# Layer norms spread over three units, first sums by half spans, and scores with all 128 rows of the array

**Trace summary.** The page is one execution under the profiler, slowest core; times in us unless marked ns, Lnnn a source line. Parts: engine busy times, 40 slices in busy tenths (PEclk is TensorE's granted clock), DMA queues, the critical chain, the costliest instruction groups (busy, mean ns, idle before and its releaser), DMA issues.

```text
span 3089.6 us, 44320 instructions; the slowest of 8 cores (3077.0 to 3089.6 us)
## 1 busy us (share of the span) xinstructions
PE 2957.5 (96%) x15968; PEld 1254.9 (41%) x15968; DVE 1466.2 (47%) x2417; ACT 1430.6 (46%) x1973; POOL 291.3 (9%) x307
## 2 busy tenths in 40 slices
PE   6899999999999999999999999998999999999999
PEld 2434433334443444444444443433344444444444
DVE  6555564673454343333335556547533333333333
ACT  5689897542232222222218989974322222222221
POOL 3223221000000000000012322200000000000000
PEclk8999999999999999999999999999999999999999
DMA  4778767202212210010071110011011001001002
GB/s 121 96 103 96 97 82 123 69 1 96 82 42 82 69 69 28 31 52 28 28 213 37 15 15 14 11 42 55 13 43 55 28 28 55 28 28 49 34 28 109
DMA packets 41556, 177.29 MB, mean 57 GB/s; under 512 B 4418, under 2 KB 4548, under 8 KB 35396
## 3 DMA queue, kind: packets, MB, share of 16 engines
q0 software_dynamic: 8560, 49.55, 12.9%
q1 hardware_dynamic: 32788, 124.90, 11.6%
HBM read 206.16 MB, written 53.48 MB: 84 GB/s over the span
## 4 chain that ended last, share of the span: by engine, by line
PE 87%; DVE 5%; issue 3%; ACT 3%; DMA 1%; POOL 0%; DVEq 0%; SPq 0%; POOLq 0%; ACTq 0%
PE psA L594 37%; PE psF L594 18%; PE psF L393 8%; PE psA L481 8%; PE psS L454 6%; PE psF L399 4%; PE psF L427 3%; PE psS L503 3%; DMA stg<-xt 1%; PE psF L518 1%; DVE ln L890 1%; DVE stg L790 1%; DVE xbuf L927 1%; ACT L628 0%; DVE ln L794 0%
## 5 line engine op out<-in xcount | busy, mean ns | idle before, releaser
L594 PE MATMUL psA<-hT,wff 128*128 128x512 bf16 x5472 | 1262.1, 381 | 2.2 <-DVE xbuf L927 2.2
L677 ACT ACTIVATE hT<-psS 128x2048 bf16<-128x2048 f32 x256 | 480.6, 1877 | 1284.6 <-PE psS L503 1284.5
L927 DVE TENSOR_TENSOR xbuf<-xbuf,psA 128x512 f32<-128x512 f32 x684 | 469.4, 687 | 719.5 <-PE psA L594 719.5
L594 PEld LDWEIGHTS psA<-hT,wff 128*128 128x128 bf16 x5472 | 523.6, 98 | 654.5 <-issue 54.8
L659 ACT ACTIVATE pt<-psS,bias 128x512 bf16<-128x512 f32 (+3 forms) x1280 | 713.3, 630 | 123.6 <-PE psS L454 109.8
L594 PE MATMUL psF<-hT,wff 128*128 128x512 bf16 x2720 | 646.2, 381 | 0.6 <-DVE xbuf L927 0.6
L927 DVE TENSOR_TENSOR xbuf<-xbuf,psF 128x512 f32<-128x512 f32 x340 | 233.6, 687 | 389.5 <-PE psF L594 389.5
L594 PEld LDWEIGHTS psF<-hT,wff 128*128 128x128 bf16 x2720 | 259.8, 98 | 322.9 <-issue 23.9
L481 PE MATMUL psA<-pt,vs 128*128 128x512 bf16 (+3 forms) x1280 | 336.2, 353 | 19.1 <-DVE pt L852 10.7
L454 PE MATMUL psS<-qs,ks 64*128 64x512 bf16 (+3 forms) x1280 | 232.9, 359 | 11.2 <-ACT pt L659 5.9
L865 DVE RECIPROCAL dt<-dt 128x128 f32<-128x128 f32 x256 | 231.6, 930 | 9.4 <-ACT dt L670 8.8
(11 more groups left out here) (79 smaller groups left out, 1197.8 us busy)
## 6 DMA issues: line engine op xcount, KB each, us to landing
wff<-wcpb SPq DMA_DIRECT2D x32, 2048.0 KB, 7.9
wcpb<-wcp POOLq DMA_DIRECT2D x16, 2048.0 KB, 22.0
xbuf<-xt SPq DMA_DIRECT2D x16, 1024.0 KB, 14.5
stg<-xt SPq DMA_DIRECT2D x64, 256.0 KB, 4.1
y<-xbuf SPq DMA_DIRECT2D x64, 256.0 KB, 2.5
wk<-wqkv POOLq DMA_DIRECT2D x16, 256.0 KB, 6.0
wq<-wqkv POOLq DMA_DIRECT2D x16, 256.0 KB, 5.6
wv<-wqkv POOLq DMA_DIRECT2D x16, 256.0 KB, 4.5
```

What stands on the lines that cost most here:

```text
L594: mm = pe.matmul(cbank(u * NCH + ec), wff_of(s, g)[:, 1024 * ec + 128 * f:1024 * ec + 128 * f + 128], hT[u % 2][:, 512 * f:512 * f + 512], ...
L677: act.activation(hT[u % 2][:, 2048 * h:2048 * h + 2048], psS[:], AF.Gelu).then_inc(gelu, 1)
L927: dve.tensor_add(xx, xx, cbank(u * NCH + ec)).then_inc(c_add, 1)
```

**Old kernel.**

| what | value |
|---|---|
| time, median of 3 (lowest, highest) | 3087.86 us (3085.12, 3089.82) |
| time of the profiled execution | 3091.13 us |
| span of the profiled execution, slowest core | 3089.6 us |
| TensorE (PE) busy | 2957.5 us, 96% |
| VectorE (DVE) busy | 1466.2 us, 47% |
| ScalarE (ACT) busy | 1430.6 us, 46% |
| GpSimd (POOL) busy | 291.3 us, 9% |
| PE, DVE, ACT busy in the first 100 us | 63.17, 56.22, 48.65 us |
| PE, DVE, ACT busy from 350 to 550 us (attention) | 188.51, 109.96, 170.45 us of 200 |
| score matmuls (L454), 64 rows | 232.9 us in 1280 |
| Q eviction on DVE (L804), each | 0.69 us at 395.69 and 402.04 us |

**Task.**

```python
x = x + attention(layernorm(x))          # 16 heads of 64, causal
x = x + feed_forward(layernorm(x))

# attention, per head
logits = q @ k.T / sqrt(64);  probs = softmax(where(qpos >= mpos, logits, -inf))
out = einsum('BSHK,EHK->BSE', probs @ v, w_o)

# feed-forward: 4 heads x 64 rails of width 16, each rail widened to 64
y = einsum('btri,hrij->bthrj', x.reshape(b, t, 64, 16), rail_maker)
z = einsum('bthrj,hrkj->bthrk', y, rail_up_proj)
out = gelu(z.reshape(b, t, -1)) @ w_cproj.T     # w_cproj: 1024 x 16384
```

**Change tried.** The scores' matmuls take all 128 partitions. A second tile `kb` is added: `ks` holds head 0's rows of K and zeros in the other 64, `kb` holds head 1's rows and zeros in the other 64. Each K unit is evicted in two halves, ScalarE for `ks` and VectorE for `kb`, GpSimd adds the two before it squares, and the zeros are written once for each sequence. At the start, means are summed from the float32 input by half spans, without casts; VectorE only works on norms there, ScalarE evicts Q and V0 and both halves of K, and V1 to V3 move into the first pair's steps. In the feed-forward stage, the sums, the variance and the normalised output of one norm are spread over three units instead of two. Left out below: declarations, and waits on the new semaphores.

```diff
     if s == 0:
         before = []
-        names = ["K0", "Q0", "V0", "K1", "Q1", "V1", "K2", "Q2", "V2", "K3", "Q3", "NK0", "NQ0", "V3", "NX0"]
+        names = ["K0", "Q0", "V0", "K1", "Q1", "K2", "Q2", "K3", "Q3", "NK0", "NQ0", "NX0"]
         for nm in names:
...
         us = pair_units(s, p + 1)
         if s == 0 and p == 0:
-            us = us + [("RL", 0, 0, i) for i in range(8)]
+            us = [("V", 0, 0, i) for i in range(1, 4)] + us + [("RL", 0, 0, i) for i in range(8)]
         items = [(u, j) for u in us for j in range(UNIT_MM[u[0]])]
...
     behind += [("M", s, 1, 1)] + [("O", s, 3, ec) for ec in range(4, 8)] + [("E", s, 1, 1)]
     return before, by_step, behind
+SUMS_BEFORE = {
+    ("K", 0): [(k, sp, h) for sp in range(2) for h in range(2) for k in "ME"],
+    ("Q", 0): [("M", 2, 0), ("E", 2, 0), ("M", 2, 1), ("E", 2, 1), ("M", 3, 0)],
+    ("V", 0): [("E", 3, 0), ("M", 3, 1), ("E", 3, 1)],
+}
 PLAN = [plan(0), plan(1)]
...
                 if uid >= 2:
                     pe.wait_ge(f_out[uid % 2], uid // 2)
+                if u in K_BEFORE:
+                    wait_k_second(pe, K_BEFORE[u])
                 if kind in ("K", "Q", "V"):
...
                 wait_unit_out(pe, ("K", s, p, 3))
                 wait_unit_out(pe, ("Q", s, p, 3))
+                wait_k_second(pe, ("K", s, p, 3))
+                if p == 0:
+                    pe.wait_ge(zero_set, 4 * (s + 1))
             if it >= 2:
...
                 mm = pe.matmul(
                     psS[:, (T % 2) * 1024 + 512 * hh + 512 - w:(T % 2) * 1024 + 512 * hh + 512],
-                    ks[sl][64 * hh:64 * hh + 64, 128 * kt:128 * kt + 128],
-                    qs[sl][64 * hh:64 * hh + 64, 512 * b + 512 - w:512 * b + 512],
+                    (ks, kb)[hh][sl][:, 128 * kt:128 * kt + 128],
+                    qs[sl][:, 512 * b + 512 - w:512 * b + 512],
                     start=True, stop=True)
...
             bi = (s * NPAIR + p) * 4 + b
             sl = slot(s, p)
-            if t == 0:
+            if s == 0 and p == 0:
+                if kt == 4 * b:
+                    wait_unit_out(pe, ("V", s, p, b))
+            elif t == 0:
                 wait_unit_out(pe, ("V", s, p, 3))
                 wait_unit_out(pe, ("V", s, p, 2))
-                if it == 0:
-                    pe.wait_ge(ones_set, 2 * (s + 1))
+            if it == 0:
+                pe.wait_ge(ones_set, 2 * (s + 1))
             if kt == 0 and bi > 0:
...
                                start=(c == 0), stop=(c == 7))
             mm.then_inc(l_mm, 1)
-        def first_sums(sp):
-            if sp >= 2:
+        def first_sums(kind, sp, h):
+            if kind == "M":
+                pe.wait_ge(x_in[2 * sp + h], 16)
+            elif sp >= 2 and h == 0:
                 pe.wait_ge(n_var, sp - 1)
-            for c in range(NCH):
-                pe.wait_ge(n_cast, NCH * sp + c + 1)
-                mm = pe.matmul(n_mean_bank(sp), onesm[:], nxc[sp % 2][:, 512 * c:512 * c + 512],
-                               start=(c == 0), stop=(c == 7))
-                if c == 7:
-                    mm.then_inc(n_mean, 1)
-                pe.wait_ge(n_sq, NCH * sp + c + 1)
-                mm = pe.matmul(n_sqr_bank(sp), onesm[:], nsq[sp % 2][:, 512 * c:512 * c + 512],
-                               start=(c == 0), stop=(c == 7))
-            mm.then_inc(n_sqr, 1)
+            for c in range(4 * h, 4 * h + 4):
+                if kind == "M":
+                    mm = pe.matmul(n_mean_bank(sp), onesf[:],
+                                   xbuf[:, c * 2048 + sp * 512:c * 2048 + sp * 512 + 512],
+                                   start=(c == 0), stop=(c == 7))
+                else:
+                    if c % 2 == 0:
+                        pe.wait_ge(n_sq, NCH * sp + c + 2)
+                    mm = pe.matmul(n_sqr_bank(sp), onesm[:], nsq[sp % 2][:, 512 * c:512 * c + 512],
+                                   start=(c == 0), stop=(c == 7))
+            if h == 1:
+                mm.then_inc(n_mean if kind == "M" else n_sqr, 1)
         pe.wait_ge(consts_in, 80)
...
                 pe.wait_ge(l_var, 6)
             else:
-                first_sums(0)
+                pe.wait_ge(onesf_set, 1)
             for u in before:
-                if s == 0 and u[0] == "K" and u[3] < 3:
-                    first_sums(u[3] + 1)
+                if s == 0:
+                    for kind, sp, h in SUMS_BEFORE.get((u[0], u[3]), []):
+                        first_sums(kind, sp, h)
                 for j in range(UNIT_MM[u[0]]):
...
                     pe.wait_ge(wff_in[(slot(s, 7) + g) % 2], 16 * (8 * s + g // 2 + 1))
                 for ec in range(NCH):
-                    if ec == 2 and u - 1 in FF_NORMS[s]:
+                    if ec == 0 and u - 1 in FF_NORMS[s]:
+                        norm_sum(FF_NORMS[s][u - 1], False)
+                    if ec == 5 and u - 1 in FF_NORMS[s]:
                         norm_sum(FF_NORMS[s][u - 1], True)
                     if ec == 4 and u + 1 < NU:
                         rail(s, u + 1, 0)
                     if ec == 6 and u + 1 < NU:
                         rail(s, u + 1, 1)
-                    if ec == 7 and u in FF_NORMS[s]:
-                        norm_sum(FF_NORMS[s][u], False)
                     n = (s * NU + u) * NCH + ec
...
             if kind == "K":
                 wait_unit_mm(act, u)
-                act.copy(ks[slot(s, p)][:, 512 * i:512 * i + 512], fbank(uid)).then_inc(f_out[uid % 2], 1)
+                act.copy(ks[slot(s, p)][0:64, 512 * i:512 * i + 512], fbank(uid)[0:64, :]).then_inc(f_out[uid % 2], 1)
+                if s == 0 and p == 0:
+                    act.copy(kb[slot(s, p)][64:128, 512 * i:512 * i + 512], fbank(uid)[64:128, :]).then_inc(kb_ev, 1)
             elif kind == "M":
...
             act.wait_ge(n_log, sp + 1)
             act.activation(nrs[sp % 2][:], nrs[sp % 2][:], AF.Exp, scale=-0.5).then_inc(n_rs, 1)
+        def first_q_out(i):
+            u = ("Q", 0, 0, i)
+            wait_unit_mm(act, u)
+            act.copy(qs[slot(0, 0)][:, 512 * i:512 * i + 512], fbank(UID[u])).then_inc(f_out[UID[u] % 2], 1)
+        def first_v_out():
+            u = ("V", 0, 0, 0)
+            wait_unit_mm(act, u)
+            vv = vs[slot(0, 0)][:, 0:1024].rearrange("p (t c) -> p t c", c=256)
+            pv = fbank(UID[u]).rearrange("p (t c) -> p t c", c=128)
+            act.copy(vv[:, :, 0:64], pv[:, :, 0:64])
+            act.copy(vv[:, :, 192:256], pv[:, :, 64:128]).then_inc(f_out[UID[u] % 2], 1)
         act.wait_ge(crow_set, 1)
         act.copy(crow[:, 1:2], crow[:, 0:1])
-        first_casts(0, 0)
-        first_casts(0, 1)
-        first_mean(0)
-        for sp in range(4):
-            if sp < 3:
-                first_casts(sp + 1, 0)
+        for sp in range(2):
+            first_squares(sp, 0)
+            first_squares(sp, 1)
+            first_mean(sp)
             first_rstd(sp)
-            if sp < 3:
-                first_casts(sp + 1, 1)
-                first_mean(sp + 1)
-            unit(("K", 0, 0, sp))
+        unit(("K", 0, 0, 0))
+        first_squares(2, 0)
+        first_squares(2, 1)
+        first_mean(2)
+        first_rstd(2)
+        first_squares(3, 0)
+        first_q_out(0)
+        first_squares(3, 1)
+        first_mean(3)
+        first_rstd(3)
+        first_v_out()
+        for i in range(1, 4):
+            unit(("K", 0, 0, i))
+            first_q_out(i)
         for s in range(2):
...
             for u in range(NU):
                 if u - 1 in FF_NORMS[s]:
-                    rstd(FF_NORMS[s][u - 1])
+                    mean_out(FF_NORMS[s][u - 1], lbank, l_mean)
                 if u in FF_NORMS[s] and FF_NORMS[s][u][1] == 1:
                     for c in range(NCH):
                         cast(FF_NORMS[s][u], c)
                 if u + 1 < NU:
                     gelus(s, u + 1, 0)
                     gelus(s, u + 1, 1)
-                if u in FF_NORMS[s]:
-                    mean_out(FF_NORMS[s][u], lbank, l_mean)
+                if u - 1 in FF_NORMS[s]:
+                    rstd(FF_NORMS[s][u - 1])
     def vector(dve):
...
             out = f_out[uid % 2]
             n = s * NPAIR + p
-            if kind == "Q":
+            if kind == "K":
+                wait_unit_mm(dve, u)
+                dve.tensor_copy(kb[slot(s, p)][64:128, 512 * i:512 * i + 512], ps[64:128, :]).then_inc(kb_ev, 1)
+            elif kind == "Q":
                 wait_unit_mm(dve, u)
...
                                   nrs[sp % 2][:], ALU.mult).then_inc(n_mul, 1)
         dve.memset(crow[:, 0:1], 1e-5).then_inc(crow_set, 1)
+        dve.memset(onesf[:], 1.0 / 1024.0).then_inc(onesf_set, 1)
         dve.wait_ge(consts_in, 80)
-        first_norm(0)
+        def zeros():
+            for i in range(2):
+                dve.memset(ks[i][64:128, :], 0.0).then_inc(zero_set, 1)
+                dve.memset(kb[i][0:64, :], 0.0).then_inc(zero_set, 1)
```

(68 more changed lines are left out.)

**Forecast.** TensorE was taken to bound the kernel nearly everywhere, busy 96% of the span. Gains of 12 + 10 + 8 less 9 made 21 us, so 3067 us was predicted, 8 times in 10 between 3046 and 3086.

**After the run.** The edit hardly moved the run time (-0.36%).

The changed kernel takes 3078.73 us, the kernel before it 3089.0 us in the same runs: a ratio of 0.9964, with a 95% interval of 0.995 to 0.9978. By that ratio it is 11 us, about half of the 21 us that were forecast. Now and then an execution of either kernel is slowed as a whole, with a lower clock on one die or both; ratios here leave such executions out.

A forecast was written before the change was run, and what follows sets the result against it.

The forecast's parts named there:

- Scores: Attention score matmuls: full-array narrow pairs save 0.29 us per query block, 19 us over 64 blocks; 12 us counted after waits.
- The price: Attention and zeros: 60 K copies of 0.69 us on VectorE, plus zeros written before the second sequence; 9 us lost.
- way to the other side: Attention: each K copy holds up a PSUM bank or mask throughout, 41 us; gains 20, time 3109 us; slower given 0.10.
- Norms of the feed-forward stage: Feed-forward stage: a third unit of slack removes waits for the last GELU and for staged casts; 10 us gained.
- The two waits that the forecast named: Feed-forward norms: waits for the last GELU, 17.0 us, and for staged casts in the mean sum, 7.1 us.
- The start: Before first scores: V3 off the chain (3.48 us), VectorE norms without evictions; three V units return in pair 0; 8 us net.

**Why the prediction came out right, and what was wrong inside it.**

The time lies in the range, and it was faster as forecast, but by luck: two errors of 23 and 32 us nearly cancel. The main cause of the measured gain is the norms' new placing: with the scores part undone, the kernel with the norms' and the start's part alone took 3049.38 us, 38 us less than before, and 33 us of that by stages are the feed-forward norms'. The scores part, forecast as the largest gain, costs 29 us of that.

**Scores, forecast to gain 12 us.** The forecast summed 19 us that narrow pairs of score matmuls save on TensorE's stream, and counted 12. Its reading of the rows held for each width: without waits a 128-wide pair takes 0.11 us against 0.26, and a 512-wide one 0.432 against 0.418. But it put the 512-wide pairs at nothing, and there are 448 of them, which lose 0.014 us each; the stream became shorter by 5.8 us a sequence, not by the 9 that were summed. The step from there to the end failed too, that these microseconds stand on the path. With K's second tile in place, going back to half the array lengthened the attentions only from 493.1 to 496.0 us and from 477.0 to 478.0. Without any of the second tile's costs the full array shortened them by 3.3 and 2.5 us, and the clock may have a share in the first of them, for TensorE's time at half clock (1.2 instead of 2.4 GHz) fell there from 20.3 to 11.0 us. In the short steps TensorE waits more: 16 of 32 pairs of 128 columns were held up in the second attention, against 9 before.

**The price, forecast as 9 us.** This is the step that was wrong: "every K unit now also needs a VectorE copy like Q's", with the remark "VectorE is 55% busy there", taken as if the idle 45% would hold most of it. Cutting that copy from 695 to 228 ns took 26 us of work from VectorE in the two attention stages and 23 us from their length. VectorE was busy 56% of the second attention before (260 of 467 us, core 6) and 61% after, but what it does there stands in one queue: in the trace after, a copy of 0.69 us and a reciprocal of 0.95 us stand in front of a mask, and the value matmul that needs it waits 0.68 us. The waits for masks in the second attention went from 16.0 us to 3.4 with the short copy (one core). The prediction's way to the other side had each copy holding up a mask, or a PSUM bank, for its whole length, 41 us in all. The masks were what was held up, but not by the whole length: 56 copies, 39 us of work, lie in the attentions, and with GpSimd's addition they cost 24.8 us there (11.3 + 13.5, against the kernel with the full array and one tile of K). The first part of a copy costs little: with copies of 228 ns, and the addition in place, the attentions took 481.9 and 465.5 us, against 481.8 and 463.5 without either. Why it is the rest that costs is not shown.

**Two terms were too small or missing.** GpSimd's addition of the two tiles was not priced; with it (and GpSimd's wait for `kb`) left out, the kernel took 3067.79 us against 3078.73, 3.0 us less in the start and about 3.3 in each attention. In attention it works through VectorE: masks that ran while GpSimd was busy took 577 ns on average (122 of 256), the others 287 (core 6); before, 83 of 256 coincided, at 447 ns. With the addition left out, the masks of the second attention fell from 432 to 373 ns on average. The zeros were in the lump of 9 us; the four memsets of 1.76 us and what follows them made the gap between the sequences 33.8 us instead of 25.9.

**Norms of the feed-forward stage, forecast as 10 us.** They brought 25.2 + 8.2 = 33.4 us (966.8 against 992.0, and 946.3 against 954.5, with the scores part undone). The mechanism was right, the size was not. The two waits that the forecast named, 24.1 us together, fell by 17.8 us on the slowest cores, not by 10, and the count of waits between instructions sees only part of the gain. On one core, where the first stage fell from 987.3 us before to 964.1 after, the time ahead of rail matmuls above their stream went from 26.2 to 14.0 us; that ahead of the norms' sums from 6.5 to 3.9, and that of the other matmuls at full clock from 16.3 to 14.1. Matmuls under the half clock had lost 6.1 us, and there were none left on that core (by the median of the cores, the time at half clock in this stage fell from 17.1 to 3.4 us). The forecast had left the clock out altogether. Before the change, TensorE sat in the queue behind a mean sum whose casts were not there yet, and the granted clock fell to half behind it. In the trace of before (timeline, core 6):

```profile
746.11 1.03 PE L518 MATMUL psF<-xc,onesm 128*128 128x512 bf16 x4
...
749.55 0.38 PE L518 MATMUL psF<-xc,onesm 128*128 128x512 bf16 x1 [2.42 <-POOL xc L980]
...
751.90 3.07 PE L594 MATMUL psF<-hT,wff 128*128 128x512 bf16 x8
```

The stretches of the same core give each engine's busy time (count) and then the granted clock, 0.59 right behind the wait, and full or nearly so before and after:

```profile
747.00:751.00 4.00, 0.96 (x4) 0.29 (x3) 0.07 (x1) 0.00 (x0) 2.07 (x4) 0.98 0.79 218
751.00:755.00 4.00, 3.98 (x11) 1.41 (x11) 0.00 (x0) 1.08 (x2) 0.38 (x1) 0.59 0.74 239
755.00:760.00 5.00, 5.00 (x25) 2.23 (x24) 4.56 (x11) 0.00 (x0) 0.00 (x0) 1.00 0.01 4
```

With the scores part undone (timeline, same core), the mean sum of the same norm still waits for casts, but 1.9 us in three waits instead of 3.0, and the matmuls behind it run at full pace, 3.61 us for sixteen instead of 3.07 for eight:

```profile
734.76 1.47 PE L547 MATMUL psF<-xc,onesm 128*128 128x512 bf16 x5
737.39 0.38 PE L547 MATMUL psF<-xc,onesm 128*128 128x512 bf16 x1 [1.16 <-POOL xc L1045]
...
739.14 3.61 PE L628 MATMUL psA<-hT,wff 128*128 128x512 bf16 x16
```

Not every such wait is gone: in the changed kernel the same core waits 2.8 us in this sum, and the sixteen matmuls behind it take 5.08 us. Over the whole span TensorE's time at half clock fell from 78.5 to 32.5 us (medians of the cores), but most of that lies elsewhere: it fell by 17.1 us in the start and 18.8 in the attentions, against 17.1 in the two feed-forward stages, and rose by 6.8 between the sequences. The granted clock of the span, before, then after (median core of each die):

```profile
die 0 (median of its cores): 3083.8 us, clock 0.985
die 1 (median of its cores): 3080.2 us, clock 0.987
```

```profile
die 0 (median of its cores): 3070.3 us, clock 0.995
die 1 (median of its cores): 3072.3 us, clock 0.995
```

Which part of the new placing frees the rails, and which the sums, no run separates.

**The start, forecast as 8 us net.** With the scores part undone, the start is 15.8 us shorter and the first attention, which takes in V1 to V3, 8.0 longer: 7.8 us net. In the changed kernel the start's gain is 12.1 us, since the second half of K's eviction and GpSimd's addition stand on its chain. Which part of the new start gains what, no run separates.

So the terms were: norms +33 against a forecast of 10, start +8 against 8, and the scores with all they cost -29 against 12 - 9 = 3. What is left open is where the other half of the full array's 5.8 us a sequence would go without VectorE's copies: the means by width show waits in the 128-wide and 512-wide steps, but no run separated exponentials from masks there, nor either from the clock.

**What to carry to other kernels.**

A saving on the busiest engine counts only where that engine's own stream sets the pace; look at the shortest steps, where the other engines' work per step is the same and its time is not, and sum over every shape, also one that loses a little many times (here 448 times 0.014 us). Work added to an in-order queue can cost most of its length if something urgent regularly stands behind it, although that engine's busy share is low: here 26 us taken off copies gave back 23 us, on an engine that was 61% busy. And a change of two independent parts should be priced, and timed, part by part; here one part was worth 38 to 40 us and the other cost 29.

**What the runs showed of the hardware.**

- A pair of score matmuls on half the array pays about 0.1 us before it and about 0.1 us behind it, whatever its width: its cost before the change was 0.258 us at 128 columns and 0.418 at 512, of which the columns themselves take 0.054 and 0.216, and with the full array both gaps are gone. The Trainium skill, TensorEngine Tiling (Array Packing), section Key Properties, states that a change of the tiling mode drains TensorE; the traces agree, with these numbers. For two heads at once, this takes back nearly the whole factor of two at 512 columns (0.418 us against 0.432 for two full matmuls in turn).
- VectorE's masks (two bfloat16 inputs in SBUF) took 228 to 294 ns alone (287 on average) and up to 1.38 us while GpSimd worked (577 on average; one core of the changed kernel). The Trainium skill, SBUF — State Buffer, section "SBUF: two separate sides", states that a VectorE instruction with two SBUF inputs and a GpSimd instruction that reads SBUF hold a shared pair of ports in turn. The trace fits in the main: GpSimd's addition ran from 1850.21 to 1851.35 us, and the mask that started at 1850.33 ended 0.15 us after it.
- The sums over float32 data were four times as long on TensorE as those over bfloat16 values: 3.43 us for four chunks of 512 columns, recorded as eight instructions, and 0.88 us for four of the squares, one behind the other on the chain of the changed kernel's start:

```profile
17.51 3.43 PE psS L564 x8
20.94 0.88 PE psA L570 x4
```

  The float32 sums were not free: on the slowest core 13.3 us of them stand on that chain. The start became shorter all the same, from 92.7 to 80.6 us; what the sums without casts give by themselves, no run shows. TensorE had 27.3 us at half clock (1.2 instead of 2.4 GHz) before the first scores in the kernel before, with its casts and short sums, and 10.2 us in the changed one (medians of the cores).
